# A recurrent block in turns of 8 steps instead of 16, with thresholds from the loop register, 1 KB rows and a reordered prologue

**Profiler page.** How to read it: one execution, slowest core, us unless ns; L and a number is a source line. 1 busy time by engine, 2 the same in 40 slices (tenths; PEclk the granted TensorE clock), 3 DMA queues, 4 the chain that set the end, 5 groups by cost and what they waited for, 6 DMA issues and landing times.

```text
span 374.1 us, 41613 instructions
## 1 busy us (share of the span) xinstructions
PE 358.5 (96%) x18895; PEld 241.1 (64%) x18895; DVE 90.5 (24%) x433; ACT 157.1 (42%) x1026; POOL 3.7 (1%) x13
## 2 busy tenths in 40 slices
PE   6979999999999999999999999999999999999995
PEld 3667666666666666666666666666666666666663
DVE  2212122122212212221221222122122212212221
ACT  1223444444444444444444444444444444444442
POOL 3000000000000000000000000000000000000000
PEclk9999999999999999999999999999999999999999
DMA  3000000000000000000000000000000000000000
GB/s 99 11 4 9 14 12 9 14 14 11 11 14 12 9 14 14 11 11 14 12 10 14 14 11 11 14 11 11 14 14 10 11 14 11 11 14 14 10 4 14
DMA packets 9749, 5.14 MB, mean 14 GB/s; under 512 B 844, under 2 KB 9680, under 8 KB 9744
## 3 DMA queue, kind: packets, MB, share of 16 engines
q1 hardware_dynamic: 9120, 4.27, 4.0%
q10 hardware_dynamic: 544, 0.52, 0.4%
q0 software_dynamic: 80, 0.26, 0.2%
HBM read 2.95 MB, written 2.10 MB: 14 GB/s over the span
## 4 chain that ended last, share of the span: by engine, by line
PE 95%; issue 2%; DMA 1%; SPq 0%; DVE 0%; ACT 0%; DVEq 0%
PE z_all L224 60%; PE idle_ps L211 19%; PE lin_ps L224 5%; PE input_ps L224 4%; PE rows_ps L216 2%; PE rows_ps L219 2%; DMA x_rows<-in_x_dram 1%; PE input_ps L233 1%; PE lin_ps L233 1%; SPq L157 0%; ACT h_t L453 0%; SPq L163 0%; DVE sum_t L364 0%; DVE out_rows L377 0%; DVE z_all L373 0%
## 5 line engine op out<-in xcount | busy, mean ns | idle before, releaser
L224 PEld LDWEIGHTS z_all<-h_t,wh_sb 128*32 128x32 f32 x16384 | 200.8, 112 | 120.1 <-ACT h_t L453 102.4
L224 PE MATMUL z_all<-h_t,wh_sb 128*32 128x4 f32 x16384 | 246.8, 178 | 8.0 <-issue 2.3
L453 ACT ACTIVATE h_t<-z_all 128x4 f32<-128x4 f32 x1024 | 155.6, 174 | 210.8 <-PE z_all L224 209.7
L211 PE MATMUL idle_ps<-zeros 128*32 128x512 bf16 x331 | 128.4, 392 | 0.0
L373 DVE TENSOR_TENSOR z_all<-input_ps,bias_t 128x64 f32<-128x64 f32 x66 | 15.3, 233 | 143.3 <-ACT h_t L453 140.9
L352 DVE TENSOR_TENSOR lin_t<-lin_ps,demod 128x128 f32<-128x128 f32 x33 | 9.6, 292 | 117.2 <-PE lin_ps L224 115.3
L211 PEld LDWEIGHTS idle_ps<-zeros 128*32 128x32 bf16 x331 | 33.4, 102 | 1.1 <-issue 0.8
L224 PE MATMUL lin_ps<-xs_t,w_sb 128*32 128x64 f32 x1024 | 27.5, 226 | 0.0
L224 PE MATMUL input_ps<-x_next,wx_sb 128*32 128x64 f32 x1024 | 26.8, 223 | 0.0
L364 DVE TENSOR_TENSOR sum_t<-x_now,h_t 128x32 f32<-128x32 f32 x130 | 21.6, 207 | 5.1 <-issue 5.1
L224 PEld LDWEIGHTS lin_ps<-xs_t,w_sb 128*32 128x32 f32 x1024 | 18.8, 112 | 0.0
(11 more groups left out here) (30 smaller groups left out, 15.4 us busy)
## 6 DMA issues: line engine op xcount, KB each, us to landing
x_rows<-in_x_dram SPq DMA_DIRECT2D x66, 32.0 KB
out_dram<-out_rows SPq DMA_DIRECT2D x64, 32.0 KB
w_sb<-in_L_cond_weight_dram ACTq DMA_DIRECT2D x1, 256.0 KB, 2.8
wx_sb<-in_L_cond_Wx_dram ACTq DMA_DIRECT2D x1, 256.0 KB, 3.1
wh_sb<-in_L_cond_Wh_dram POOLq DMA_DIRECT2D x1, 256.0 KB, 4.4
cond_rows<-in_cond_dram SPq DMA_DIRECT2D x1, 4.0 KB
bias_t<-in_L_cond_b_dram SPq DMA_DIRECT2D x1, 1.0 KB, 4.0
```

Of the source, the lines that this page charges most:

```text
L211: nc.tensor.matmul(idle_ps[0:Q, 0:n], zeros[:, 0:Q], zeros[:, 0:n], start=True, stop=True, tile_position=(0, 0))
L224: last = nc.tensor.matmul(dst[Q * q:Q * (q + 1), :], weights[:, at:at + Q], moving, tile_position=(0, Q * q), **flags)
L453: nc.scalar.activation(h_t[:, half, h_at:h_at + B], z_columns(s % 2, half, z_at, z_at + B), ACT.Tanh).then_inc(h_ready[half], 1)
```

**Old kernel.**

| what | value |
|---|---|
| median of 3 runs | 378.52 us (378.06 to 379.08) |
| profiled execution | 376.24 us, span 374.1 us |
| mean granted clock of TensorE | 0.999 |
| TensorE matmul busy | 358.5 us (96%) |
| ScalarE busy | 157.1 us (42%) |
| VectorE busy | 90.5 us (24%) |
| DMA | 5.14 MB, 14 GB/s over the span |
| first tiles of step 0 | at 13.06 us |
| filler matmul on the chain that ended last | 0.30 to 0.43 us before 35 us, 0.21 us from 36.76 us on |

**Task.**

```python
def _L0_cond_ref(Efou, y, weight):            # x: (4, 512, 256), y = cond: (4, 256)
    ys = y * (1.0 / np.sqrt(256))
    d = rsqrt(einsum('bi,io->bo', ys * ys, weight * weight) + 1e-08)
    return einsum('bsi,io->bso', Efou * ys[:, None, :], weight) * d[:, None, :]

def _L1_cond_ref(x, h0, Wx, Wh, b):           # h0 = cond
    xp = einsum('ntd,dh->nth', x, Wx) + b
    def step(prev_h, xp_t):
        next_h = tanh(xp_t + prev_h @ Wh)
        return (next_h, next_h)
    _, hs = scan(step, h0, swapaxes(xp, 0, 1))
    return swapaxes(hs, 0, 1)

x = x + _L0_cond_ref(x, cond, W0)
x = x + _L1_cond_ref(x, cond, Wx, Wh, b)
```

**Patch.** A turn has 8 steps, and there are 64 of them; the tiles for tokens, the products and the transposes are half as wide or made of two halves. Loads and stores move whole rows of 1 KB, one transfer for each turn, and are issued after step 2 and step 6; their loop is written out. TensorE's loop counts in steps, so that a threshold is the loop register plus a constant. In a turn, the products stand after steps 2, 3, 5 and 6, the transposes, each behind a filler of 64 columns, after steps 0 and 4, and fillers of 512 columns after steps 1 and 7. Before the loop the products are made in tiles, the one with Wx as a sum of x and the first product, half of the squares is taken on ScalarE, and Wh is loaded from ScalarE's queue.

```diff
-L = 16
-WINDOW = 1
+L = 8
+HL = L // 2
 FILL = 512
 X_TRANSPOSE = 0
-LINEAR = (5, 6)
-OUT_TRANSPOSE = 7
-INPUT = (9, 10)
+LINEAR = (2, 3)
+OUT_TRANSPOSE = 4
+INPUT = (5, 6)
+LOAD_AT = 2
+STORE_AT = 6
...
-        x_rows = sb("x_rows", [P, 2, P])
+        x_rows = sb("x_rows", [N, 2, D])
+        out_rows = sb("out_rows", [N, D])
...
-        def turns(engine, turn):
-            with nc.Fori(0, BLOCKS, engines=(engine.engine,)) as i:
-                turn(i)
-        def token_rows(dram, t0, half):
-            return dram[:, bass.ds(t0, L), half * P:(half + 1) * P]
+        def turns(engine, first, step):
+            return nc.Fori(first, first + BLOCKS * step, step, engines=(engine.engine,))
+        def token_rows(dram, t0):
...
+                return sp.dma_start(x_rows[:, slot, :], token_rows(x, t0)).then_inc(loaded, DMA)
...
             def load(i):
                 sp.wait_ge(x_transposed, i + 2)
-                load_rows(0, (i + 2) * L, x_loaded)
+                sp.wait_ge(z_ready[0], i * L + LOAD_AT + 1)
+                load_rows(0, min(i + 2, BLOCKS - 1) * L, x_loaded)
...
             def store(i):
                 sp.wait_ge(out_rows_ready, i + 2)
-                store_rows(i * L)
+                if i < BLOCKS - 1:
+                    sp.wait_ge(z_ready[0], (i + 1) * L + STORE_AT + 1)
+                sp.dma_start(token_rows(out, i * L), out_rows[:]).then_inc(out_stored, DMA)
...
             load(0)
-            with sp.Fori(1, BLOCKS - 2) as i:
+            for i in range(1, BLOCKS - 1):
                 load(i)
                 store(i - 1)
-            sp.wait_ge(x_transposed, BLOCKS)
-            load_rows(0, (BLOCKS - 1) * L, x_loaded)
-            store(BLOCKS - 3)
             store(BLOCKS - 2)
             store(BLOCKS - 1)
-            sp.wait_ge(out_stored, HALVES * DMA * (BLOCKS + 2))
+            sp.wait_ge(out_stored, DMA * (BLOCKS + 2))
...
-                nc.tensor.transpose(xt_ps, x_rows[:, slot, :], ident[:]).then_inc(x_transposed, 1)
+                for half in range(HALVES):
+                    last = nc.tensor.transpose(xt_ps[:, half * N:(half + 1) * N],
+                                               x_rows[:, slot, half * P:(half + 1) * P], ident[0:N, 0:N])
+                last.then_inc(x_transposed, 1)
             def transpose_out():
-                nc.tensor.transpose(out_ps, sum_t[:].rearrange("p h b t -> p (h b t)"), ident[:]).then_inc(out_transposed, 1)
-            def by_tiles(dst, weights, half, moving, quads=range(QUADS), **flags):
-                for q in quads:
+                for half in range(HALVES):
+                    last = nc.tensor.transpose(out_ps[:, half * P:(half + 1) * P],
+                                               sum_t[:, half].rearrange("p b t -> p (b t)"), ident[:])
+                last.then_inc(out_transposed, 1)
...
-            pe.wait_ge(xs_ready, 1)
+            pe.wait_ge(w0_loaded, DMA)
+            pe.wait_ge(xs_ready, L)
             for half, k in PIECES:
-                last = whole_array_piece(lin_ps, w0_sb, xs_t, half, k)
+                last = piece_of_product(lin_ps, w0_sb, xs_t, half, k)
             last.then_inc(lin_summed, 1)
-            stream_zeros(1536)
             pe.wait_ge(wx_loaded, DMA)
-            pe.wait_ge(x2_ready, 1)
+            pe.wait_ge(x_t_ready, L)
+            pe.wait_ge(energy_ready, 1)
+            by_tiles(input_ps[:, 0:HALVES * N], zeros, 0, zeros[:, 0:HALVES * N], start=True, stop=True)
             for half, k in PIECES:
-                last = whole_array_piece(input_ps, wx_sb, x2_next, half, k)
+                piece_of_product(input_ps, wx_sb, x_t, half, k, start=False, stop=True, skip_group_check=True)
+            stream_zeros(256)
...
+            for k in range(HALVES):
+                pe.wait_ge(lin_first_ready, k + 1)
+                for half in range(HALVES):
+                    last = piece_of_product(input_ps, wx_sb, lin_t, half, k, start=False, stop=True,
+                                            skip_group_check=True)
             last.then_inc(input_summed, 1)
+            stream_zeros(256)
             pe.wait_ge(wh_loaded, DMA)
...
+            def recurrence(turn, s):
+                before = B * ((s - 1) % L)
+                at = B * (s // 2)
                 waited = set()
                 for k, half in ORDERS[s % 2]:
                     if k not in waited:
-                        pe.wait_ge(h_ready[k], i * L + s + 1)
+                        pe.wait_ge(h_ready[k], turn + s if s else turn)
                         waited.add(k)
-                    last = by_tiles(z_columns(s % 2, half, SLOT * u, SLOT * (u + 1)), wh_sb[:, k], half,
-                                    h_t[:, k, h_end - SLOT:h_end], start=False, stop=True, skip_group_check=True)
+                    last = by_tiles(z_columns(s % 2, half, at, at + B), wh_sb[:, k], half,
...
+            with turns(pe, 1, L) as turn:
                 for s in range(L):
                     if s < 2:
-                        pe.wait_ge(z_seeded, 2 * i + 1 + s)
-                    recurrence(i, s)
+                        pe.wait_ge(z_seeded[s], turn)
+                    recurrence(turn, s)
                     if s == X_TRANSPOSE:
-                        pe.wait_ge(x_loaded, HALVES * DMA * (i + 1))
+                        pe.wait_ge(x_loaded, turn * (DMA // L) + (DMA - DMA // L))
+                        stream_zeros(HALVES * N)
                         transpose_x(0)
...
+                            pe.wait_ge(xs_ready, turn + (2 * L - 1))
+                            pe.wait_ge(x_t_ready, turn + (2 * L - 1))
...
+                        pe.wait_ge(sum_ready, turn + (HL - 1))
+                        stream_zeros(HALVES * N)
                         transpose_out()
...
+            dve.wait_ge(lin_summed, 1)
             dve.wait_ge(demod_ready, 1)
-            make_x2(1)
-            dve.wait_ge(x2_ready, 1)
+            for half in range(HALVES):
+                factor = demod[:, half].rearrange("p (b o) -> p b o", o=1).broadcast_to([P, B, L])
+                nc.vector.tensor_tensor(lin_t[:, half], rows(lin_ps[:, half * N:(half + 1) * N]), factor, ALU.mult)\
+                    .then_inc(lin_first_ready, 1)
+            dve.wait_ge(z_opened, 1)
+            dve.wait_ge(bias_loaded, DMA)
+            dve.wait_ge(input_summed, 1)
+            for parity in range(2):
+                seed(parity, 1)
+            dve.wait_ge(lin_first_ready, HALVES)
+            dve.wait_ge(x_t_ready, L)
+            nc.vector.tensor_tensor(x2_next[:], lin_t[:], x_t[:], ALU.add).then_inc(x2_ready, L)
+            dve.wait_ge(x2_ready, L)
+            dve.wait_ge(out_cleared, 3)
...
-            act.dma_start(wx_sb[:], split_rows(wx)).then_inc(wx_loaded, DMA)
             act.wait_ge(minus_half_set, 1)
             nc.scalar.activation(tanh_probe[:], minus_half[0:1, 0, 0:1], ACT.Tanh).then_inc(tanh_loaded, 1)
-            def turn(i):
+            act.dma_start(wx_sb[:], split_rows(wx)).then_inc(wx_loaded, DMA)
+            act.wait_ge(w0_loaded, DMA)
+            nc.scalar.activation(w0_sq[:, 1], w0_sb[:, 1], ACT.Square).then_inc(w0_sq_ready, 1)
+            act.dma_start(wh_sb[:], split_rows(wh)).then_inc(wh_loaded, DMA)
```

More of the change, by code:

```diff
@@ L37, in build_cond_residual_rnn @@
     BLOCKS = T // L
-    HL = L // 2
     N = B * L
-    PAD = (WINDOW - 1) * B
-    SLOT = WINDOW * B
     SLOTS = L // 2
-    assert HALVES == 2 and D == HALVES * P and T == BLOCKS * L and L % 4 == 0 and BLOCKS >= 4
-    assert HALVES * N == P and SLOTS * SLOT <= BANK
-    assert X_TRANSPOSE < LINEAR[0] and LINEAR[-1] < OUT_TRANSPOSE < HL < INPUT[0] and INPUT[-1] < L - 2
+    assert HALVES == 2 and D == HALVES * P and T == BLOCKS * L and BLOCKS >= 4 and N <= P
+    assert X_TRANSPOSE < LINEAR[0] and LINEAR[-1] < HL <= OUT_TRANSPOSE < INPUT[0] and INPUT[-1] < L - 1
+    assert X_TRANSPOSE < LOAD_AT and OUT_TRANSPOSE < STORE_AT and DMA % L == 0
     ctx = ExitStack()
@@ L80, in build_cond_residual_rnn @@
         x2_now = sb("x2_now", [P, HALVES, B, L])
-        h_t = sb("h_t", [P, HALVES, PAD + L * B])
+        h_t = sb("h_t", [P, HALVES, L * B])
         sum_t = sb("sum_t", [P, HALVES, B, L])
-        out_rows = sb("out_rows", [P, P])
         z_all = bank("z_all", 2 * HALVES)
@@ L90, in build_cond_residual_rnn @@
         idle_ps = bank("idle_ps")
-        xt_ps, out_ps = rows_ps[:, 0:P], rows_ps[:, P:2 * P]
+        xt_ps, out_ps = rows_ps[:, 0:HALVES * N], rows_ps[0:N, HALVES * N:HALVES * N + D]
         cond_ps = lin_ps[:, 0:HALVES * B]
@@ L104, in build_cond_residual_rnn @@
         x_first_loaded = sem("x_first_loaded")
-        x_loaded = sem("x_loaded")
         zeros_set = sem("zeros_set")
-        h_cleared = sem("h_cleared")
         out_cleared = sem("out_cleared")
@@ L120, in build_cond_residual_rnn @@
         z_opened = sem("z_opened")
+        lin_first_ready = sem("lin_first_ready")
         z_ready = [sem("z0_ready"), sem("z1_ready")]
```

(175 more changed lines are left out.)

**Predicted.** The prediction took the recurrence of 512 steps (TensorE tiles, Tanh, next tiles) as the bound. From 378.5 us it added 4 for turns and subtracted 6 for start, stalls, pace and last store: 376.5 us, between 368 and 387.

**Effect.** New time over old: 1.178, so slower.

| what | value |
|---|---|
| median after | 445.72 us (445.29 to 445.74) |
| median before, beside it | 378.29 us (377.67 to 379.08) |
| after / before | 1.178, 95% interval 1.175 to 1.180: slower by 67 us |
| profiled execution after | 445.71 us, span 443.9 us |
| first tiles of step 0 | at 9.13 us (before: 13.06) |

The first view is the page of the kernel after: the busy time of each engine, three of the rows of 40 slices, and one group of instructions (count | busy us, mean ns).

The account below looks back on a forecast made before the run.

Parts of the forecast that it names:

- the step itself I expect unchanged: In the recurrence loop: a plain step would keep its time of 0.66 us, as in the kernel before.
- should come earlier: Early in the loop: the faster pace TensorE reaches later would arrive sooner, a gain of 1.5 us.
- the strongest way to the other side: In the loop: TensorE stays at its early pace, two steps 1.65 us, about 430 us; no own chance, slower overall 0.34.
- The price of the rival: The whole kernel's time if TensorE stays at its early pace: about 430 us; no own chance, slower overall 0.34.
- The turn beyond its steps: Jump, thresholds, products and transposes that don't fit: 0.22 us a turn, 2.2 us more in all, 4 with caution.
- The start and the end: Before and after the loop: one smaller transfer and narrower products start it some 3 us earlier; halved last store, 0.5 us.
- The stalls for issue in the first pass: In the loop's first pass: a body half as long should save about 1 us of issue stalls.
- The last store: At the kernel's end: the last store is half as large, a gain of 0.5 us.

**Why the prediction was wrong.**

The main cause: with 8 steps to a turn only two of eight steps keep the filler, a matmul of 512 columns of zeros that computes nothing, and TensorE stays at half its pace, 1.2 instead of 2.4 GHz, for the whole kernel. The filler takes 0.43 us on the chain that ended last near the kernel's end, where it took 0.21 us before. With nothing changed but more filler in each turn (512 columns at four of the eight steps, 256 at the other four) the kernel took 387.6 us instead of 445.7, and the filler 0.21 us. With 512 columns at four of the steps and none after the products the pace stayed low, and it took 492.8 us. With turns of 16 steps and everything else of the change kept, it took 372.6 us.

- **The step that failed: "the step itself I expect unchanged", and that the faster pace "should come earlier".** The forecast carried the 0.66 us of a plain step over into a turn that streams much less filler. In the kernel after a step takes 0.835 us on the mean of a turn, and the faster pace, which was to come earlier for a gain of 1.5 us, never comes. The early pace was seen in the trace, and its lasting was named as the strongest way to the other side, at about 430 us; it was left out of the range, which ended at 387. The change cut the long fillers from ten in 16 steps to two in 8; nothing read from the trace before said that so few would do. With its filler cut to 64 columns and nothing else, the kernel before went from 376.8 to 437.1 us: in the old loop the long filler, which does no work of its own, was worth some 60 us.
- **The price of the rival**, that TensorE stays at its early pace, was 16 us short. It took two steps of before at 1.65 us, 0.825 each with a long filler on the chain; 512 of those are 422 us, so its 430 left 8 us for the start and the end. In the kernel after, six of the eight steps take 0.68 to 0.93 us and the two with transposes 0.97 and 1.13: 6.68 us a turn, 0.835 a step. So 64 turns are 428 us, close to the 422, and 16 us of start and end come on top within the span.
- **The turn beyond its steps** was taken as 0.22 us and is larger at full pace too: with the filler at all eight steps (387.6 us) a turn took 5.73 us, less 8 × 0.66 is 0.45 us. Most of it lies in the steps with the two transposes, 0.80 and 0.94 us, where that run has the long filler in addition. It is 15 us above the run with turns of 16 steps (372.6 us): this is what 64 turns cost with the pace restored, filler included.
- **The start and the end.** The loop began 3.9 us earlier (3 predicted). The stalls for issue in the first pass did not shrink with the loop's body (1 us predicted): 0.47, 0.83 and 0.95 us before, 1.19, 0.77 and 0.27 after. The last store, put at 0.5 us, gave that: from the last copy of the output rows to the end of the span it is 2.5 us, where it was 3.0. With turns of 16 steps, the other parts of the change gain 4.1 us (ratio 0.988): 2.9 us by the earlier start, at 10.20 instead of 13.06 us, and the turns are slightly shorter, 10.86 instead of 10.93 us (the mean of 18 turns from the transposes of the rows, which run from 160.76 to 356.18 us and, before, from 162.33 to 359.11 us), 2.2 us over 32 turns; against that, its first pass stalled about 4 us for issue instead of 2.2, and its pace came up for good at 41 us rather than 35.

The sum from runs: −4 us for the rest of the change, +15 for the 8 steps with full pace and more filler, +58 for the lost pace, 69 us against the 67 measured. These are steps from one run to the next, so they must add up; the 2 us left over are the difference between two medians of the kernel before, 376.8 and 378.3 us. The run with filler at all eight steps was made once. The last two terms are the split that this filler gives; a lighter one that still holds the pace would shift it towards the pace. What the narrower products take from the pace, apart from the missing fillers, was not separated.

**What to carry to other kernels.**

Where a trace shows one instruction at two lengths, find out what the engine did before it changed, and ask of every edit whether it takes that away. Matmuls that compute nothing can be load-bearing: when a loop is cut to another length, compare how much of them is left per step and not only per turn. Read the pace from an instruction of fixed size, since neither a busy share of 98% nor a mean granted clock of 1.00 told of half speed here.

**What the runs showed of the hardware.**

- TensorE's matmuls were counted busy 100.00 of 100 us in the kernel after (from 150 to 250 us), at half pace throughout. The Trainium skill, "TensorE: Matmul & The Clock Gate", section "What's actually happening", says that the throttled state is the default and that activity releases it. The runs agree in kind: with filler at all eight steps of a turn the pace rose (the filler of 512 columns took 0.39 us at 18.94 us and 0.21 at 25.33), and it stayed low where two or four of eight steps had one, although TensorE was counted busy.
- The chains show 0.43 and 0.21 us for the filler of 512 columns. The same page of the Trainium skill, section "Wait — 56ns, not 53.3ns?", gives 426.7 ns at the low and 215.7 ns at the high clock for back-to-back matmuls of 512 columns; the chains agree.
- A trace without records of the clock reads as a full clock. The kernel after was listed with 1.0 at half pace, while the run with turns of 16 steps and the rest of the change (372.6 us), which has records, read 0.50 at the same length of the filler. The kernel before reads 1.00 from 24 to 35 us too, with its filler at up to 0.43 us. The Trainium skill, same page, section "Seeing it yourself", warns that records of the clock have been unreliable and asks to cross-check them; in the kernel after the row was missing altogether.
- In that run with turns of 16 steps TensorE started the loop at full pace. After a stall of 0.68 us for issue at 13.92 us it worked on until 16.86, and the granted clock fell from 1.00 to 0.50 at 17.1 us, inside a stall of 1.68 us; it was 1.00 again from 41 us on.
